# Expert stage: up and gate weights multiplied once on the chip, gate product from the activations, up-product read from PSUM

### Which function is being tuned?

```python
gate = xf @ router_W[j] + router_b[j]                 # top 2 of 6, softmax over them: weights
h = jnp.einsum('nh,ehi->eni', xf, exp_Wup) + exp_bup[:, None, :]
h = jax.nn.silu(jnp.einsum('eni,eij->enj', h, exp_Wg) + exp_bg[:, None, :]) * h
eo = jnp.einsum('eni,eih->enh', h, exp_Wdown) + exp_bdown[:, None, :]
combined = jnp.einsum('ne,enh->nh', weights, eo)
s = (xf @ share_Wup + share_bup).reshape(-1, NS, I)
s = jax.nn.silu(s @ share_Wg + share_bg) * s
share_out = (s @ share_Wdown + share_bdown).sum(axis=1)
y = xf + combined + share_out                         # then an RMS norm: xf of the next round
```

### What was edited?

The product Wup Wg of each unit is formed once in the setup block (transposes of Wup, copies to SBUF, products, a copy over the gate weights), and the gate's bias becomes bup Wg + bg. In the loop the gate product reads the activations, silu reads it from its bank, and VectorE forms (up-product + bup) times silu straight from PSUM bank 0, which that instruction frees. ScalarE's copy of the up-product is gone. The order of TensorE's work in a round is now gate 0, router, up 0, then per unit: gate of the next, weight spread, up of the next, down-projection. The load of the expert weights moves from ScalarE's queue to SyncE's, ahead of the small loads.

```diff
--- before.py
+++ after.py
@@ -64,7 +64,7 @@
     "qT", "kT", "vT", "k_kept", "high", "low", "v_kept", "windows", "dup", "dup_out", "dup_out2", "bias_split", "s_ready", "s_max",
     "mT", "mT_out", "st_ready", "probs", "pv", "heads_out", "logs", "inverse", "divided", "attn",
 
-    "gate", "gate_max", "gate_exp", "w_split", "wT", "wT_out", "up", "h_out", "g_ready", "silu", "wb", "t_out",
+    "gate", "gate_max", "gate_exp", "w_split", "wT", "wT_out", "up", "g_ready", "silu", "wb", "t_half", "t_out",
     "z_part", "z_done",
     "next_var", "next_rstd",
 ]
@@ -82,6 +82,7 @@
         W = sb("W", [P, LAYERS * LAYER_W, P])
         WX = sb("WX", [P, 5, P])
         WE = sb("WE", [P, UNITS * 3, P])
+        BGATE = sb("BGATE", [P, UNITS])
         WROUT = sb("WROUT", [P, ROUNDS * EXPERTS])
         VECS = sb("VECS", [P, VEC_N])
         ROWB = sb("ROWB", [P, ROW_N])
@@ -180,12 +181,13 @@
         heads = [[mk[s][:, :], mv[s][:, :]] for s in range(STREAMS)]
         inv = [[sr[s][:, :], num[s][:, :, :].rearrange("p b t -> p (b t)")] for s in range(STREAMS)]
 
-        h_e = [[mk[s][:, :], dh[s][:, :, :].rearrange("p b t -> p (b t)")] for s in range(STREAMS)]
         silu_e = [[mv[s][:, :], num[s][:, :, :].rearrange("p b t -> p (b t)")] for s in range(STREAMS)]
         t_e = [[sr[s][:, :], kf[s][:, 0, :]] for s in range(STREAMS)]
 
+        WUPT = [kf[u // 4][:, FF - 1, u % 4 * P:(u % 4 + 1) * P] for u in range(UNITS)]
+
         setup = {n: ctx.enter_context(nc.semaphore("set_" + n)) for n in
-                 ("loads", "dup_loads", "pads", "consts", "own", "half", "wx", "we")}
+                 ("loads", "dup_loads", "pads", "consts", "own", "half", "wx", "we", "turned_out", "merged")}
         w_loaded = [ctx.enter_context(nc.semaphore(f"w_loaded{l}")) for l in range(LAYERS)]
         sig = {n: [ctx.enter_context(nc.semaphore(f"{n}{s}")) for s in range(STREAMS)] for n in SIGNALS}
         dve_own = [ctx.enter_context(nc.semaphore(f"dve_own{s}")) for s in range(STREAMS)]
@@ -247,6 +249,7 @@
             def _(sp):
                 for s in range(STREAMS):
                     load_x(sp, s, s * ROWS)
+                sp.dma_start(WE[:, :, :], we).then_inc(setup["we"], 16)
                 sp.dma_start(VECS[:, :], vec).then_inc(setup["loads"], 16)
                 sp.dma_start(ROWB[:, :], rows).then_inc(setup["loads"], 16)
                 sp.dma_start(CONST[:, :], const).then_inc(setup["loads"], 16)
@@ -266,10 +269,42 @@
                     act.dma_start(W[:, LAYER_W * l:LAYER_W * (l + 1), :], wl[:, LAYER_W * l:LAYER_W * (l + 1), :]
                                   ).then_inc(w_loaded[l], 16)
                 act.dma_start(WX[:, :, :], wx).then_inc(setup["wx"], 16)
-                act.dma_start(WE[:, :, :], we).then_inc(setup["we"], 16)
 
                 nc.scalar.activation(NEGW[:, :], VECS[:, VEC["decay"]:VEC["decay"] + LAYERS], ACT.Exp).then_inc(
                     setup["own"], 1)
+
+                act.wait_ge(setup["merged"], 1)
+                for half in range(2):
+                    last = nc.scalar.activation(kf[half][:, FF - 1, :], ps[1][:, half, :], ACT.Identity)
+                last.then_inc(setup["turned_out"], 1)
+                act.wait_ge(setup["merged"], 3)
+                nc.scalar.activation(WE[:, UNITS:2 * UNITS, :].rearrange("p u c -> p (u c)"),
+                                     ps[0][:, 0:2, :].rearrange("p a b -> p (a b)"), ACT.Identity)
+                act.wait_ge(setup["loads"], 16 * 3)
+                nc.scalar.activation(BGATE[:, 0:SHARED], ps[0][:, 2, 0:SHARED], ACT.Identity,
+                                     bias=VECS[:, VEC_SBG:VEC_SBG + 1])
+                for e in range(EXPERTS):
+                    nc.scalar.activation(BGATE[:, SHARED + e:SHARED + e + 1], ps[0][:, 2, SHARED + e:SHARED + e + 1],
+                                         ACT.Identity, bias=VECS[:, VEC_BG + e:VEC_BG + e + 1])
+
+            @block.tensor
+            def _(pe):
+
+                pe.wait_ge(setup["we"], 16)
+                pe.wait_ge(setup["loads"], 16 * 3)
+                for u in range(UNITS):
+                    last = nc.tensor.transpose(ps[1][:, u // 4, (u % 4) * P:(u % 4 + 1) * P], WE[:, u, :], IDENT)
+                last.then_inc(setup["merged"], 1)
+                pe.wait_ge(setup["turned_out"], 1)
+                for u in range(UNITS):
+                    last = nc.tensor.matmul(ps[0][:, u // 4, (u % 4) * P:(u % 4 + 1) * P], WUPT[u],
+                                            WE[:, UNITS + u, :], start=u % 4 == 0, stop=True, skip_group_check=True)
+                last.then_inc(setup["merged"], 1)
+                for u in range(UNITS):
+                    at = VEC_SBUP + u if u < SHARED else VEC_BUP + u - SHARED
+                    last = nc.tensor.matmul(ps[0][:, 2, u:u + 1], WE[:, UNITS + u, :], VECS[:, at:at + 1],
+                                            start=u == 0, stop=True, skip_group_check=True)
+                last.then_inc(setup["merged"], 1)
 
             @block.vector
             def _(dve):
@@ -570,26 +605,25 @@
                             else:
                                 pe.wait_ge(sig["x_new"][s], j)
                             transposes(s, x if j else xn, 0).then_inc(sig["xT"][s], 1)
-                        def up(u):
-
-                            for s in both:
-                                if u:
-                                    pe.wait_ge(sig["h_out"][s], UNITS * j + u)
-                                else:
-                                    pe.wait_ge(sig["h"][s], 2 * LAYERS + 2 + j)
-                                product(s, WE[:, u, :], xT[s][:, :], 0).then_inc(sig["up"][s], 1)
-
                         def gate(u):
                             n = UNITS * j + u
                             for s in both:
-                                pe.wait_ge(sig["h_out"][s], n + 1)
-                                if n:
+                                if u == 0:
+                                    pe.wait_ge(sig["h"][s], 2 * LAYERS + 2 + j)
+                                else:
 
                                     pe.wait_ge(sig["silu"][s], n)
-                                product(s, WE[:, UNITS + u, :], h_e[s][u % 2], 1).then_inc(sig["g_ready"][s], 1)
-
-
-                        up(0)
+                                product(s, WE[:, UNITS + u, :], xT[s][:, :], 1).then_inc(sig["g_ready"][s], 1)
+
+                        def up(u):
+                            n = UNITS * j + u
+                            for s in both:
+                                if u:
+
+                                    pe.wait_ge(sig["t_half"][s], n)
+                                product(s, WE[:, u, :], xT[s][:, :], 0).then_inc(sig["up"][s], 1)
+
+                        gate(0)
                         for s in both:
                             for b in range(ROWS):
                                 last = nc.tensor.matmul(ps[s][:, 2, b * EXPERTS:(b + 1) * EXPERTS],
@@ -597,8 +631,7 @@
                                                         WROUT[:, j * EXPERTS:(j + 1) * EXPERTS],
                                                         start=b == 0, stop=True, skip_group_check=True)
                             last.then_inc(sig["gate"][s], 1)
-                        gate(0)
-                        up(1)
+                        up(0)
                         for u in range(UNITS):
                             n = UNITS * j + u
                             if u == SHARED:
@@ -608,23 +641,26 @@
                                         last = nc.tensor.transpose(ps[s][0:WROWS, 2, b * P:(b + 1) * P], wts[s][:, b, :],
                                                                    IDENT)
                                     last.then_inc(sig["wT"][s], 1)
+                            if u < UNITS - 1:
+                                gate(u + 1)
                             if u >= SHARED:
                                 for s in both:
                                     if u == SHARED:
                                         pe.wait_ge(sig["wT_out"][s], j + 1)
                                     else:
-                                        pe.wait_ge(sig["t_out"][s], n)
+                                        pe.wait_ge(sig["t_out"][s], EXPERTS * j + u - SHARED)
 
                                     product(s, WSEL[:, u - SHARED:u - SHARED + 1].broadcast_to([WROWS, P]), wT[s][:, :],
                                             2).then_inc(sig["wb"][s], 1)
                             if u < UNITS - 1:
-                                gate(u + 1)
+                                up(u + 1)
                             for s in both:
-                                pe.wait_ge(sig["t_out"][s], n + 1)
+                                if u < SHARED:
+                                    pe.wait_ge(sig["t_half"][s], n + 1)
+                                else:
```

(37 more changed lines are left out.)

### What does the profiler show before the change?

One profiled execution on the slowest core, in us unless ns is written; L12 is line 12 of the kernel. 1 busy time (PEld: TensorE's weight loads), 2 busy tenths in 40 slices (PEclk: granted clock), 3 DMA queues, 4 the chain that ended last, 5 costly groups with the idle time before them and its releaser, 6 DMA issues. The chain is left out here.

```text
span 1837.3 us, 19644 instructions
## 1 busy us (share of the span) xinstructions
PE 1269.7 (69%) x6976; PEld 844.3 (46%) x6976; DVE 1209.3 (66%) x3077; ACT 817.5 (44%) x1290; POOL 149.4 (8%) x185
## 2 busy tenths in 40 slices
PE   1766677789266667688836676769864666776986
PEld 1434356455144445655514444565542344465553
DVE  6888753565688865356568886535666888644565
ACT  2554444534255544544335554445424445444542
POOL 2000010010100001000000000000010000100001
PEclk8877787989588778789958787779886788877998
DMA  4000000000000000000000000000000000000000
GB/s 171 1 0 1 6 18 1 1 1 1 24 1 1 0 6 18 1 1 1 1 24 1 1 0 17 7 1 1 1 5 21 1 1 0 23 1 1 1 1 12
DMA packets 14828, 17.13 MB, mean 9 GB/s; under 512 B 2158, under 2 KB 11516, under 8 KB 14588
## 3 DMA queue, kind: packets, MB, share of 16 engines
q1 hardware_dynamic: 13852, 10.40, 1.9%
q10 hardware_dynamic: 864, 5.31, 0.8%
HBM read 13.61 MB, written 2.10 MB: 9 GB/s over the span
## 5 line engine op out<-in xcount | busy, mean ns | idle before, releaser
L400 PE MATMUL ps<-CONST,xn 128*128 128x128 f32 x320 | 82.1, 414 | 280.1 <-DVE xn L847 179.9
L410 PE MATMUL ps<-mk,W 128*128 128x512 f32 x320 | 193.2, 742 | 59.1 <-DVE mk L862 59.1
L400 PEld LDWEIGHTS ps<-CONST,xn 128*128 128x128 f32 x320 | 53.9, 206 | 299.8 <-DVE xn L847 183.9
L369 POOL TENSOR_TENSOR rstd<-veps,HALF 128x4 f32<-128x4 f32 x96 | 99.1, 1032 | 1125.8 <-DVE veps L839 961.3
L642 ACT ACTIVATE hp<-ps,VECS 128x512 f32<-128x512 f32 x64 | 49.8, 778 | 270.5 <-PE ps L400 270.5
L987 DVE TENSOR_REDUCE smax<-ps 128x16 f32<-128x2048 f32 x32 | 73.2, 2287 | 105.7 <-PE ps L466 105.7
L405 PE MATMUL ps<-W,kf 128*128 128x128 f32 x1024 | 127.4, 278 | 16.9 <-ACT kf L652 16.9
L410 PEld LDWEIGHTS ps<-mk,W 128*128 128x128 f32 x320 | 71.2, 236 | 146.9 <-issue 135.7
L410 PE MATMUL ps<-mr,WE 128*128 128x512 f32 x256 | 131.7, 640 | 0.0
L405 PEld LDWEIGHTS ps<-W,kf 128*128 128x128 f32 x1024 | 119.0, 192 | 23.1 <-ACT kf L652 23.1
L847 DVE TENSOR_SCALAR xn<-x,mvar,rstd 128x128 f32<-128x128 f32 x320 | 89.2, 361 | 29.0 <-POOL rstd L369 26.9
(11 more groups left out here) (179 smaller groups left out, 2676.7 us busy)
## 6 DMA issues: line engine op xcount, KB each, us to landing
W<-wl ACTq DMA_DIRECT2D x4, 832.0 KB, 7.5
x<-xs SPq DMA_DIRECT2D x10, 256.0 KB, 3.2
ctxs<-ctxT SPq DMA_DIRECT2D x8, 256.0 KB, 3.6
kf<-bias_rows SPq DMA_DIRECT2D x8, 256.0 KB, 2.8
out<-xn SPq DMA_DIRECT2D x8, 256.0 KB, 2.3
WE<-we ACTq DMA_DIRECT2D x1, 1536.0 KB, 13.7
kf<-dup SPq DMA_DIRECT2D x2, 512.0 KB
WX<-wx ACTq DMA_DIRECT2D x1, 320.0 KB, 10.2
```

The costliest lines, as they stand in the source:

```text
L369: nc.gpsimd.tensor_tensor(rstd[s][:, :], veps[s][:, :], HALF[:, :], ALU.pow).then_inc(sig["rstd"][s], 1)
L400: last = nc.tensor.transpose(ps[s][:, bank, b * P:(b + 1) * P], src[s][:, b, :], IDENT)
L410: return nc.tensor.matmul(ps[s][:, bank, :], w, src, start=start, stop=stop)
```

### What were the times without the change?

| what | value |
|---|---|
| median of 3 runs (lowest to highest) | 1834.55 us (1831.29 to 1837.0) |
| profiled execution: span | 1837.3 us |
| TensorE, VectorE, ScalarE busy | 69%, 66%, 44% of the span |
| from 336 to 372 us, inside a round: TensorE, VectorE, ScalarE busy of 36 us | 34.83, 18.80, 20.77 us |
| granted TensorE clock in that stretch, share of full | 0.95 |
| ScalarE's copy of an up-product (L791), mean of one | 688 ns |
| VectorE's silu times copy (L1062), median of one | 691 ns |
| VectorE's product with a PSUM operand (L1087), mean of one | 685 ns |
| ScalarE's plain copy of a 512-wide tile (L781) | 598 ns |
| expert weights (1536 KB), from issue to landing | 13.7 us |
| TensorE's wait ahead of a round's last down-projection | 1.26 us |

### What did the forecast say?

The prediction took TensorE to set the pace in the expert stage, at 6.07 us a unit. It summed 1834.5 + 6.5 (round starts) + 4.5 (setup) to about 1845.5 us, range 1834 to 1855.

### What happened to the run time?

Change in run time: +1.0%.

The changed kernel takes 1853.56 us, median of 4 runs (1852.53 to 1855.47), beside 1834.1 us before on the same chip (1831.29 to 1837.0): 1.0104 of before, 95% interval 1.0089 to 1.0119. Slower, by 19.5 us.

What follows compares the result with a forecast made beforehand.

Steps and rivals of the forecast that it cites:

- The start of a round: Each of eight rounds: unit 1's up-product waits behind VectorE's router work; net 0.5 to 1.1 us a round, 4 to 9 in all.
- the wait for the turned router weights: Router part of each round: a gate product fills this wait, giving back 0.37 us and about as much at the second stream.
- The setup: Once before the loop: a new chain of transposes, copies and products, estimated at 10 to 12 us, adds 3 to 7 us.
- The way to no slowdown: Setup hides behind loads; covered router wait and 1.26 us tail wait pay for later starts; about 1831 us, faster given 0.11.
- ScalarE's work: Expert stage: 64 pairs of up-product copies of 0.69 us go, counted as nothing because steady units do not wait for ScalarE.
- The two terms of the sum: Added to the time before: 6.5 us for the starts of the eight rounds and 4.5 us for the setup.

### Why the prediction came out as it did

**Main cause.** The change makes TensorE wait at the start of every round. VectorE now empties the bank of the up-product, and VectorE's first product comes behind the router's ranking of both streams; so the up-product of the round's second unit, which used to run ahead, stands behind it. The wait there is 2.74 us where 0.80 us stood. With ScalarE's copy put back for the first unit of a round alone, the kernel took 1826.2 us instead of 1853.6: these 27.3 us are more than the whole loss of 19.5. In the profiles of these two the eight rounds differ by 31 us. Some 13 us of that is the later start itself, 1.6 us a round. Some 18 us is TensorE's clock, which fell to 1.2 GHz (granted 0.50) in the changed kernel and not in the other: 2.75 us at the end of each of four first rounds of a pair, and 1.7 us behind the start's wait of each of four second rounds. About 3 us of that come back, since the next round starts sooner after a slow tail (6.3 for 7.1 us). That the longer wait by itself makes the clock fall is not shown: the falls also went in kernels that kept it, as told below.

**The start of a round: right in its mechanism, and in its size.** The prediction said that the up-product of the second unit would fall behind VectorE's router work, and that the wait for the turned router weights would be covered. Both are seen: 2.74 us ahead of that product, and a gate product between the transposes and the weight spread with no wait named. It priced the net at 0.5 to 1.1 us a round against the kernel before. Up to the last down-projection the eight rounds grew by 11.1 us. Of these 6.8 are the clock behind the start's wait (1.7 us, four times) and 0.5 the tail wait (1.38 for 1.26 us, four times). On the other side the kernel before spent more of its starts at a granted clock of 0.50, 25 us in all for 19, which cost it some 3 us: a start with 4.2 us at 0.50 came to its first down-projection 1.45 us later than one with 1.2 us. So about 7 us are left for the starts, 0.9 a round. That is the 1.8 us of two products that now come behind the wait, less the 1 us by which the third down-projection follows sooner on the first (12.16 for 13.14 us).

**The setup: right.** It was put at 3 to 7 us, 4.5 in the sum, and the loop began 4.80 us later (26.92 for 22.12 us). ScalarE's last copies, 23.34 to 25.4 us, stand at the end of the new chain. The way to no slowdown that the prediction named, a setup hidden behind the loads and a later start paid for by the wait at the round's end, did not come: the 4.80 us stayed, and that wait was 1.38 us for 1.26.

**ScalarE's work: right.** The prediction counted nothing for the copies taken away. ScalarE's busy time fell from 817.5 to 734.0 us, and the steady units still follow at 6.07 us, since TensorE's matmuls lie end to end there.

**What the sum left out: the clock.** All terms were taken at the clock that the rows before had. The tail groups, a round's last down-projection and its bias products, took 2.05 us each in every round before, and 3.07 and 3.78 us in the changed kernel's first rounds. That made 11 us in the tails and 6.8 at the starts of the second rounds; 3.2 came back between the rounds and some 3 at the starts, so some 11.5 us are left that no term held. The two terms of the sum, 6.5 and 4.5 us, stand beside some 7 and 4.8 measured. So 1853.6 lies near the upper end of the range of 1834 to 1855, not at its centre of 1845.5. That it lies inside the range at all is partly luck. The three measured parts, added to the median of 1834.1 before, come to about 1857 us, and the 4 us between lie in stages that did not change and in what the kernel before itself varies by (1831.3 to 1837.0 us).

**What lets the clock fall.** Not a wait's length alone. The kernel before with a slower form of VectorE's product had the very same 1.38 us ahead of the last down-projection and kept its clock; so did the changed kernel with the first copy put back. Nor the long wait earlier in the round: with one product more between the two waits the fall was gone (2.05 and 2.05 us) and with two more it was back (3.21 and 3.78 us), both with the same two waits. And with the wait at the tail shortened alone, to 0.61 us, the long waits at the start stayed and the clock fell neither behind them nor at the tail. What these runs leave is where the wait lies in time. Counted from the moment at which the granted clock last rose to 1.00, the waits of 2.74 to 2.77 us at a round's start went without a fall where they ended 7.9 to 8.3 us on, and with one where they ended 9.1 to 9.3 us on. The waits of 1.38 us at the tail ended 48.7 to 49.7 and 52.1 to 52.2 us on in the three kernels without a fall, 50.4 and 53.9 us on in the two with one. These are readings of one profiled execution of each kernel, and they do not show why these moments matter. The Trainium skill says on its page "TensorE: Matmul & The Clock Gate", in the section "What's actually happening", that "the default state is throttled, and activity releases the throttle", and a little further on that the hardware's look at activity is free-running and isn't set back when a kernel starts. The traces agree as far as they reach: the clock is at 0.50 at the start of a round and rises during the first products, and waits of one length (1.38 us, 2.77 us) go with and without a fall. What exactly decides a given fall stays open; that it was not the slower VectorE product is shown, as that form in the kernel before took 1835.1 us for 1835.3.

**What stays open.** How much of the 27.3 us a start wait costs in another kernel can't be read from here: its 13 us of later starts belong to the change, while its clock part depends on where the waits happened to lie. The tail wait made shorter in the first rounds, with nothing else changed, gave 13.7 us (1839.9 us); together with the copy it gave nothing more (1827.1 for 1826.2 us). And the kernel with one copy kept is faster than the kernel before, 0.9949, in spite of 4.8 us of setup, so the rest of the change is worth having. The part of that which the rows name is the covered wait for the router's weights: the third down-projection of a round follows the second after 6.94 us for 7.63, 5.5 us over the eight rounds. The rest was not taken apart.

### What carries over to other kernels?

When a bank's reader is moved from one engine to another, look at what the new engine has to do first, at the start of a stage as well as in the steady state: here the copies of seven units could go, and that of the first unit of each round could not. Keep the copy only where the engine that would read the bank instead comes late. And where a sum rests on matmuls at full clock, look at the granted clock behind each wait that the change makes longer or moves: here a wait of 1.38 us was followed in four rounds by 2.75 us lost at the lower clock. Where its waits lie moved the time of this kernel by more than its work did: 6.9 us more of TensorE work cost nothing, and some 3 us less of waiting gave 13.7. A gain or loss of that size needs a look at the clock before it is put down to the change.

### What did the runs show of the hardware?

More TensorE work cost no time: with a product of 1.7 us added to each of four first rounds the kernel took 1853.2 us beside 1853.6, as the clock no longer fell at their ends. VectorE's three-operand product took 0.75 us with its first operand in PSUM and 0.75 us with both its tiles in SBUF, beside 0.69 us for the two-operand form. A wait of 1.38 us went with a fall of the clock in the four first rounds of two kernels and without one in those of three others.
